# Attention's transposes and values products one step later, with three buffers of probabilities

**Profile.** One profiled execution on the slowest core, in us unless ns is written; L12 is line 12 of the kernel. 1 busy time (PEld: TensorE's weight loads), 2 busy tenths in 40 slices (PEclk: granted clock), 3 DMA queues, 4 the chain that ended last, 5 costly groups with the idle time before them and its releaser, 6 DMA issues.

```text
span 309.3 us, 7379 instructions
## 1 busy us (share of the span) xinstructions
PE 294.7 (95%) x2164; PEld 258.4 (84%) x2165; DVE 206.2 (67%) x768; ACT 176.9 (57%) x331; POOL 159.4 (52%) x184
## 2 busy tenths in 40 slices
PE   1999989999999999999999999999999999999996
PEld 1566767778779776888889999999999999988885
DVE  4656789776757768495854666666666666546876
ACT  2697478747855364733234777777777777433230
POOL 6200306657646575747640177777777777760000
PEclk9999999999999999999999999999999999999999
DMA  7922125101111110101332233333333331008972
GB/s 195 334 74 73 35 70 172 55 9 52 38 43 33 39 45 26 63 19 54 114 119 55 54 103 103 99 100 104 113 89 93 102 98 61 29 3 229 293 226 69
DMA packets 32086, 28.48 MB, mean 92 GB/s; under 512 B 3991, under 2 KB 28704, under 8 KB 32064
## 3 DMA queue, kind: packets, MB, share of 16 engines
q1 hardware_dynamic: 27520, 19.73, 23.1%
q0 software_dynamic: 4544, 8.47, 8.2%
HBM read 15.63 MB, written 13.47 MB: 94 GB/s over the span
## 4 chain that ended last, share of the span: by engine, by line
PE 87%; DVE 6%; ACT 3%; DMA 2%; POOL 1%; issue 1%; SPq 0%; DVEq 0%
PE ps L1128 11%; PE ps L915 11%; PE ps L917 11%; PE ps L916 11%; PE ps L1064 9%; PE ps L979 9%; PE ps L952 7%; PE ps L966 5%; PE ps L1107 3%; PE ps L1000 3%; PE ps L934 2%; ACT prob L427 2%; PE ps L938 2%; DMA smalls<-small 2%; DVE nmax L608 1%; PE ps L930 1%
## 5 line engine op out<-in xcount | busy, mean ns | idle before, releaser
L390 POOL DMA_INDIRECT ybuf<-yrow,yid x78 | 77.1, 989 | 41.3 <-DVE yrow L844 21.3
L369 POOL DMA_INDIRECT xbuf<-xrow,pos x64 | 63.4, 990 | 21.0 <-issue 18.0
L834 DVE TENSOR_TENSOR ehid<-esil,ps 128x512 f32<-128x512 f32 x39 | 26.8, 687 | 33.8 <-ACT esil L536 33.7
L915 PE MATMUL ps<-gT_hi,w_slot 128*128 128x256 f32 x156 | 47.2, 303 | 0.1
L501 ACT ACTIVATE sil<-ps 128x512 f32<-128x512 f32 x32 | 19.1, 598 | 47.0 <-PE ps L917 46.9
L917 PE MATMUL ps<-gT_hi,w_slot 128*128 128x256 f32 x156 | 43.9, 282 | 0.0
L916 PE MATMUL ps<-gT_lo,w_slot 128*128 128x256 f32 x156 | 43.9, 281 | 0.0
L1128 PE MATMUL ps<-w_dn,ehid 128*128 x312 | 41.3, 275 | 0.2 <-issue 0.2
L547 ACT ACTIVATE w_slot<-w_parts 128x1024 fp32r x39 | 41.0, 1052 | 0.4 <-issue 0.4
L536 ACT ACTIVATE esil<-ps 128x512 f32<-128x512 f32 x39 | 23.3, 597 | 28.5 <-PE ps L917 27.2
L1128 PEld LDWEIGHTS ps<-w_dn,ehid 128*128 128x128 f32 x312 | 38.3, 192 | 0.5 <-issue 0.4
(11 more groups left out here) (140 smaller groups left out, 574.0 us busy)
## 6 DMA issues: line engine op xcount, KB each, us to landing
xg<-xbuf SPq DMA_DIRECT2D x39, 130.0 KB
raw<-wall SPq DMA_DIRECT2D x10, 256.0 KB, 2.8
xrow<-ybuf SPq DMA_DIRECT2D x8, 256.0 KB, 5.4
xbuf<-padrow SPq DMA_DIRECT2D x15, 130.0 KB, 2.9
out<-x_all SPq DMA_DIRECT2D x7, 256.0 KB, 4.2
x_all<-x SPq DMA_DIRECT2D x3, 512.0 KB, 7.2
w_dn<-wall SPq DMA_DIRECT2D x1, 1280.0 KB, 8.3
ybuf<-yrow,yid POOLq DMA_INDIRECT x78, 2.3
```

The lines of the kernel that those rows point to most:

```text
L369: pl.indirect_dma_start(out=xbuf, out_offset=bass.IndirectOffsetOnAxis(ap=pos[:, g, n:n + 1], axis=0), in_=xrow[k][b % 2][:, tile, :], in_ ...
L390: pl.indirect_dma_start(out=ybuf, out_offset=bass.IndirectOffsetOnAxis(ap=yid[q][:, k:k + 1], axis=0), in_=yrow[q][:, k, :], in_offset=Non ...
L915: pe.matmul(dst, a_lo, b_hi, start=True, stop=False)
```

**Timings so far.**

- median of three runs: 311.74 us
- the profiled execution: its time, its span: 311.09 us, 309.3 us
- TensorE (PE) busy: 294.7 us, 95% of the span
- VectorE (DVE) busy: 206.2 us, 67%
- ScalarE (ACT) busy: 176.9 us, 57%
- GpSimd (POOL) busy: 159.4 us, 52%
- share of TensorE in the chain that ended last: 87%
- mean granted clock of TensorE: 1.0 of full speed

**Task.**

```python
# x: (4, 1024, 128) float32; 8 experts, 2 shared ones, top 2, hidden size 256
def attn(x, Wk, Wq, Wv):
    K, Q, V = (einsum('btc,kc->btk', x, W) for W in (Wk, Wq, Wv))
    scores = einsum('bqc,bkc->bqk', Q, K) / sqrt(C)
    weights = softmax(where(causal, scores, -inf))
    return einsum('bqk,bkc->bqc', weights, V)

def ffn(x, ...):
    shared = sum(swiglu(x, sw1[i], sw3[i], sw2[i]) for i in range(2))
    rw, sel = top_k(x @ router_w.T + expert_bias, 2)
    combine = softmax(rw) scattered to the 8 experts
    return shared + sum(combine[:, e] * swiglu(x, w1[e], w3[e], w2[e]) for e in range(8))

x = x + attn(layernorm(x), Wk, Wq, Wv)
x = x + ffn(layernorm(x), ...)
```

**Modification.** The transposes of step n's probabilities are issued in step n + 2 and not n + 1, the values products in n + 3 and not n + 2. What follows them (the sum into x, the second layernorm, `t2`, logits, ranks) moves a step later as well. A third buffer holds probabilities. In ScalarE's program each step now has the next batch's eviction, the eviction of the transposes and then the exponential; before, the exponential came first in every even step. Behind the last step there is now one more step of transposes and values products, and the last-but-one group's `t2`; that group's logits come behind the first unit of the shared experts.

```diff
-        prob = [sb(f"prob{n}", [P, T]) for n in range(2)]
+        prob = [sb(f"prob{n}", [P, T]) for n in range(3)]
...
-        hs = [[a[:, h * 512:h * 512 + 512] for a in (prob, pT)[n] for h in range(2)] for n in range(2)]
+        hs = [[a[:, h * 512:h * 512 + 512] for a in ((prob[2], prob[0]), pT)[n] for h in range(2)] for n in range(2)]
...
# ScalarE
-                act.activation(prob[k % 2][:, 0:(i + 1) * P], bank(2 * (k % 2), (i + 1) * P), ACT.Exp,
+                act.activation(prob[n % 3][:, 0:(i + 1) * P], bank(2 * (k % 2), (i + 1) * P), ACT.Exp,
...
-                if k == 1 and b:
+                if k == 2 and b:
                     weights(2 * b - 2)
-                if k == 5 and b:
+                if k == 6 and b:
                     weights(2 * b - 1)
-                if k % 2 == 0:
-                    exp(n)
                 if n < 2:
                     fill_out(0, 4 + n)
                 if more and k >= 2:
                     fill_out(b + 1, k - 2)
-                pT_out(n - 1)
-                if k % 2:
-                    exp(n)
+                pT_out(n - 2)
+                exp(n)
                 if more and k < 2:
                     normalise(b + 1, 4 * k, 4 * k + 4)
-                if k == 3 and b:
+                if k == 4 and b:
                     t2_out(2 * b - 1)
                     row_copy(2 * b - 1)
-                if k == 7:
-                    t2_out(2 * b)
-                    row_copy(2 * b)
+                if k == 0 and b:
+                    t2_out(2 * b - 2)
+                    row_copy(2 * b - 2)
...
+            pT_out(NA - 2)
+            t2_out(NG - 2)
             pT_out(NA - 1)
+            row_copy(NG - 2)
             silu(0, 0)
...
# VectorE
+                if k == 3 and b:
+                    norm_2(2 * b - 1)
+                if k == 7:
+                    norm_2(2 * b)
+                add_attn(n - 3)
+                if k == 1 and b:
+                    top_two(2 * b - 2)
                 if k == 2 and b:
-                    norm_2(2 * b - 1)
-                if k == 6:
-                    norm_2(2 * b)
-                add_attn(n - 2)
-                if k == 0 and b:
-                    top_two(2 * b - 2)
-                if k == 1 and b:
                     aggr_2(2 * b - 1)
                     positions(2 * b - 2)
...
-                if k == 5:
+                if k == 6:
                     aggr_2(2 * b)
...
+            add_attn(NA - 3)
             add_attn(NA - 2)
             top_two(NG - 2)
             mul(0, 0)
...
# TensorE
-                p_transpose(n - 1)
-                pv(n - 2)
+                p_transpose(n - 2)
+                pv(n - 3)
+                if k == 1 and b:
+                    logits(2 * b - 2)
+                if k == 2 and b:
+                    ranks(2 * b - 2)
+                if k == 5 and b:
+                    logits(2 * b - 1)
+                if k == 6 and b:
+                    ranks(2 * b - 1)
+                if k == 4 and b:
+                    t2(2 * b - 1)
                 if k == 0 and b:
-                    logits(2 * b - 2)
...
+                    t2(2 * b - 2)
...
-            logits(NG - 2)
+            p_transpose(NA - 2)
+            pv(NA - 3)
+            t2(NG - 2)
             p_transpose(NA - 1)
             after(pe, "wlo", NX - 1)
             up(0, 0)
             pv(NA - 2)
+            logits(NG - 2)
             up(0, 1)
             pv(NA - 1)
             ranks(NG - 2)
```

More of the change, by code:

```diff
@@ L703, in _ @@
                     row_max(n)
-                if k == 2 and b:
-                    norm_2(2 * b - 1)
-                if k == 6:
-                    norm_2(2 * b)
-                add_attn(n - 2)
-                if k == 0 and b:
-                    top_two(2 * b - 2)
-                if k == 1 and b:
+                if k == 3 and b:
[5 more added lines that the diff above has]
+                    top_two(2 * b - 2)
+                if k == 2 and b:
                     aggr_2(2 * b - 1)
                     positions(2 * b - 2)
-                if k == 4 and b:
+                if k == 5 and b:
                     top_two(2 * b - 1)
-                if k == 5:
+                if k == 6:
                     aggr_2(2 * b)
@@ L965, in p_transpose @@
                     for j in range(j0, j1):
-                        last = pe.transpose(bank(chunk_bank(c), P, (j - j0) * P), prob[k % 2][:, j * P:(j + 1) * P], ident[:])
+                        last = pe.transpose(bank(chunk_bank(c), P, (j - j0) * P), prob[n % 3][:, j * P:(j + 1) * P], ident[:])
                     last.then_inc(S["pT"], 1)
```

**Forecast.** TensorE was taken to bound the attention steps; 2.3 + 0.5 + 0.7 - 1.0 - 0.5 = 2.0 us less gave 309.8 us, with a range of 308.3 to 311.5.

**Effect.** Run time went up by 1.4%.

The kernel took 316.52 us (four runs, 314.28 to 318.11) against 311.88 us before: a ratio of 1.0143, with a 95% interval of 1.0088 to 1.0198. It is slower. The four runs lie far apart, and in the order of TensorE's mean granted clock: 318.11 and 317.64 us at 0.989, 315.41 us at 0.995, 314.28 us at full clock. The profiled execution is the slowest of them, with a span of 316.4 us against 309.3.

A forecast was written before the change was run, and what follows sets the result against it.

The forecast's parts named there:

- the 0.4 us wait for the sum: TensorE's values products waiting for the previous step's sum into x: claimed to stay at 0.4 us.
- the forecast of 2.0 us less: Whole kernel: gains of 2.3, 0.5 and 0.7 us less losses of 1.0 and 0.5 us, ending at 309.8 us.
- the transposes' wait for the exponential, 2.3 us: TensorE in the attention steps: four waits totalling 2.3 us, claimed to go nearly whole.
- 0.5 was forecast: Attention steps: 0.5 us claimed lost to waits that move to the scores.
- the logits' 0.7 us: Behind the last step: the 0.7 us wait for t2's eviction ahead of the logits, claimed to go.
- the eviction's 0.5 us: Attention steps: 0.5 us of waiting for the eviction of the transposes, claimed mostly hidden by a step of slack.
- the start would lose about 1 us: Start of attention: TensorE has less to do while the first exponentials are made; 1 us estimated lost.
- The rival that was named: Exponential behind evictions delays scores 0.1 us in each of 32 steps: 3.2 us, ending 312.9; slower by over 0.2%: chance 0.12.

**Why the prediction was wrong.**

**The main cause.** The change is slower because of the place that VectorE's sum into x got. VectorE works its program in order, and in two steps of a batch the sum stands behind the step's row maximum and the second layernorm's multiplication of 1.1 to 1.3 us. Before, these were the steps of two and four key tiles, and TensorE had the scores of seven and five key tiles to cover them. Moved by one step, the block follows the longer row maxima of seven and five key tiles, and TensorE covers it with a step of three key tiles, or with the next batch's first step, in which it has about 0.9 us of work (36.99 to 37.87 us), or, behind the last step, with no scores at all. TensorE's next values products wait for the sum: 0.4 us before, 6.7 us after in five waits; the two longest, 2.1 and 2.0, lie in a batch's first step. With the sum alone put ahead of the multiplication the changed kernel took 307.88 us instead of 316.52, and 1.2 us of these waits were left.

The root that the multiplication needs from GpSimd is the smaller part. VectorE stood waiting for it only once in the changed kernel, 1.0 us in the second of the long waits, and 3.0 us in four waits in the kernel before; elsewhere the root was ready when the row maximum was done, or less than 0.1 us later.

The Trainium skill says in "TensorE: Matmul & The Clock Gate", section "Architectural detail: the array is 16× 32×32, not 1× 128×128", that ScalarE's and VectorE's queues are strictly first in, first out. The trace agrees: products done by 37.15 us had no sum until 39.30, with the row maximum and the multiplication ahead of it.

**The step that failed** was the sentence that the 0.4 us wait for the sum would stay, because values products still wait for the sum of the step before. The dependence was the same; what lay between its two ends was not. I took the wait's size from the kernel before without asking which step of TensorE's work covered it, and the steps differ: one to eight key tiles, with or without the next batch's projections. Putting the wait at 6.7 us, or at 7.8 with the one that the profile names for an eviction, turns the forecast of 2.0 us less into 4.3 or 5.4 us more, so 316.0 or 317.1 us before any loss of clock, where 314.28 was measured at full clock. Of the surplus 1.4 us is settled: in the kernel before too VectorE's order cost more than the 0.4 us that showed as a wait, since moving the sum there gained 1.8 us. Where the rest went stays open.

**The clock was missing from the sum.** In the profiled execution TensorE ran after the two standstills at 0.50 of its clock, the lower of its two levels (1.2 of 2.4 GHz), for over 3 us each. By the stretches 40 to 50 us (mean 0.84) and 70 to 80 us (0.83) this lost, by my estimate, 1.6 + 1.7 = 3.3 us. With the standstills filled by products that were thrown away the kernel took 314.09 us at full clock, so 2.4 us of the median of 316.52 is the clock. Single runs of the changed kernel lay between 314.28 us at full clock and 318.11 at 0.989.

**What was right.** That the transposes' wait for the exponential, 2.3 us, would go nearly whole: none is left, and the scores, which wait for an earlier exponential, wait 0.2 us in its place (0.5 was forecast). That the logits' 0.7 us and the eviction's 0.5 us would go: both did. That the start would lose about 1 us: beside the 0.2 us just named TensorE waits 0.7 + 0.2 = 0.9 us between 14 and 25 us for evictions that it did not wait for there before. With the sum put ahead of the multiplication in both kernels, the one before takes 310.25 us and the changed one 307.88: there the change brings 2.4 us, near the 2.0 us of the forecast.

**The rival that was named** for a slower end, the exponential behind the evictions holding up the scores, was not what happened: the scores waited 0.2 us in all, and with the old order of ScalarE put back alone the kernel took 316.07 us and still waited 7.9 us for the sum.

**What to carry to other kernels.**

When a stage of a software pipeline moves by a step, list what each engine's queue has ahead of every result that another engine waits for, and what the waiting engine does meanwhile in the very step where it now falls; the shortest step decides, not the mean. In an in-order queue, put the work that frees a buffer or a bank for the bounding engine ahead of work that nobody waits for yet, whether that work is long itself or waits for a third engine. A standstill of TensorE is to be priced with the half clock that can follow it.

**What the hardware showed beyond that.**

- A standstill of TensorE of about 2 us was followed by half clock for over 3 us in some executions and not in others: in the kernel after at 38 and at 72 us, but not behind the same 2.1 us standstill in the profiled execution with ScalarE's old order (315.06 us, clock 0.999). The times of the kernel after spread from 314.28 to 318.11 us, in the order of their clocks. A standstill of 0.9 us had no such fall behind it (38.40 us with the sum moved; clock 0.999 to 1.0 in all four runs).
- In the kernel before, where the trace shows only 0.4 us of waiting for the sum, moving the sum ahead of the multiplication gained 1.8 us; TensorE's idle time in the attention steps fell by 0.75 us. The Trainium skill, "Perfetto Trace Analysis", section "Identifying the Most-Contended Engine", warns that the busy share of matrix products is not a good measure of how near TensorE is to its limit, because they are pipelined. No run here shows whether that is why part of the gain is not seen as idle time.
